# Graph attention: two of three units' logits over PSUM, and the first group's maxima taken during the node update

### What does this kernel compute?

```python
# third layer, node update
upd = silu(concat([h, aggr], -1) @ U1 + c1) @ U2 + c2
return h + upd
# fourth layer, attention: 2 heads of 64
h = (feat @ W).reshape(N, H, D)
el = sum(h * attn_l[None], -1)
er = sum(h * attn_r[None], -1)
e = leaky_relu(el[src] + er[dst], 0.2)
m = segment_max(e, dst, N)
ee = exp(e - m[dst])
s = segment_sum(ee, dst, N)
alpha = ee / s[dst]
out = segment_sum(alpha[:, :, None] * h[src], dst, N)
out = relu((out + gat_bias.reshape(1, H, D)).reshape(N, H * D))
return relu(out @ lin_W + lin_b)
```

### Which lines change?

Two parts. First, group 0's masks and maxima leave the attention phase. `update_nodes` now makes them, in round s for the source blocks of group s-2, right behind that group's logits on VectorE and behind the normalization on ScalarE; `best` lies in a tensor that both phases share, and TensorE turns it at the start of the attention phase. Second, a unit goes over PSUM unless its number is a multiple of three, two of three in place of one of two. The two PSUM buffers, the waits and the counters follow.

```diff
 update_nodes:
+        masks, minus_half = sb("masks", [P, MB, MOV * P]), sb("minus_half", [P, 1])
+        def blocks_at(s):
+            if s < 2:
+                return []
+            s0, k = GROUPS[s - 2]
+            return list(range(s0, s0 + k))
 scalar:
+                def mask(i):
+                    k = GROUPS[0][1]
+                    need(a, bestd, 2 * (i - MB + 1))
+                    a.activation(masks[:, i % MB, 0:k * P], C[:, i, 0:k * P], ACT.Identity, bias=minus_half[:],
+                                 scale=BIG).then_inc(masked, 1)
...
                         layer_norm(None, a, None, stats, root, counts, z, X[:, s0:s0 + k, :], st, mv, rs, nm, k,
                                    "a").then_inc(normed, 1)
+                    for i in blocks_at(s):
+                        mask(i)
 vector:
+                def take_best(i):
+                    k = GROUPS[0][1]
+                    v.wait_ge(masked, i + 1)
+                    for h in range(2):
+                        b = best[:, h, 0:k * P]
+                        t = masks[:, i % MB, 0:k * P]
+                        if i == 0:
+                            ins = v.tensor_scalar(b, t, logit[:, 0, i, h:h + 1], None, ALU.min)
+                        else:
+                            v.wait_ge(bestd, 2 * (i - 1) + h + 1)
+                            ins = v.scalar_tensor_tensor(b, t, logit[:, 0, i, h:h + 1], b, ALU.min, ALU.max)
+                        ins.then_inc(bestd, 1)
...
                     if s >= 2:
                         logits_of(s - 2)
+                    for i in blocks_at(s):
+                        take_best(i)
 attention:
-        best = sb("best", [P, 2, MOV * P])
+        best = tab["best"]
         def in_psum(u):
-            return u % 2 == 1
+            return u % 3 != 0
+        def in_sbuf_until(u):
+            return (u + 2) // 3
+        def in_psum_until(u):
+            return u - in_sbuf_until(u)
...
-                    pe.wait_ge(high_done, u // 2 + 1)
-                    nc.tensor.matmul(pz[:, u // 2 % 2, 0:k * P], ones3[:], low_row[:, n % 2, 0:k * P], start=False, stop=False,
+                    pe.wait_ge(high_done, in_psum_until(u) + 1)
+                    nc.tensor.matmul(pz[:, in_psum_until(u) % 2, 0:k * P], ones3[:], low_row[:, n % 2, 0:k * P], start=False, stop=False,
...
 high(u):
-                    if u < 4:
+                    if u < 3:
                         a.wait_ge(pz_begun, 2)
                     else:
-                        a.wait_ge(exps, u - 3)
+                        a.wait_ge(exps, u - 2)
...
 scalar, ahead of the units:
-                for i in range(NB):
-                    mask(0, i)
                 row(0)
                 a.wait_ge(chain, 2)
                 high(1)
+                high(2)
...
 leak(u):
-                    need(v, exps, u - 2 * LB + 1)
+                    need(v, exps, u - 3 * LB + 1)
...
 vector, ahead of the units:
-                for i in range(NB):
-                    take_best(0, i)
                 take_top(0)
-                for u in range(0, AHEAD, 2):
+                for u in range(0, AHEAD, 3):
                     leak(u)
```

More of the change, by code:

```diff
@@ L1374, in layer_norm @@
     return m
+BIG = 1e30
+MB = 4
 def update_nodes(nc, ctx, dram, tab):
@@ L1398, in update_nodes @@
         xt = sb("xt", [128, 2, MOV * P])
+        masks, minus_half = sb("masks", [P, MB, MOV * P]), sb("minus_half", [P, 1])
+        C, logit, best = tab["counts"], tab["logit"], tab["best"]
         prod = sb("prod", [P, 2, MOV, 128])
@@ L1403, in update_nodes @@
         names = ("loaded", "const", "turned", "cat", "first", "sig", "hid", "second", "chain", "stats",
-                 "root", "normed", "xturned", "xt", "heads", "heads_out", "taken")
+                 "root", "normed", "xturned", "xt", "heads", "heads_out", "taken", "masked", "best")
         loaded, const, turned, catd, first, sig, hidd, second, ch, stats, root, normed, xturned, xtd, heads, \
-            heads_out, taken = map(sem, names)
+            heads_out, taken, masked, bestd = map(sem, names)
+        def blocks_at(s):
[3 more added lines that the diff above has]
+            return list(range(s0, s0 + k))
         with nc.Block() as block:
@@ L1426, in _ @@
                 p.memset(tab["heads"][:], 1.0).then_inc(const, 1)
-                p.wait_ge(const, 3)
+                p.memset(minus_half[:], -BIG / 2).then_inc(const, 1)
+                p.wait_ge(const, 4)
                 p.affine_select(out=eye[:], in_=eye[:], compare_op=ALU.not_equal, fill=1.0, base=0,
@@ L1433, in _ @@
                 pe.wait_ge(loaded, 16 * 8)
-                pe.wait_ge(const, 4)
+                pe.wait_ge(const, 5)
                 def turn(g):
@@ L1506, in _ @@
                 a.wait_ge(loaded, 16 * 8)
-                a.wait_ge(const, 4)
+                a.wait_ge(const, 5)
+                def mask(i):
[3 more added lines that the diff above has]
+                                 scale=BIG).then_inc(masked, 1)
                 def take(g):
@@ L1542, in _ @@
                 v.wait_ge(loaded, 16 * 8)
-                v.wait_ge(const, 4)
+                v.wait_ge(const, 5)
                 n = [0]
+                def take_best(i):
[10 more added lines that the diff above has]
+                        ins.then_inc(bestd, 1)
                 def link(ins):
@@ L1590, in _ @@
                         logits_of(s - 2)
-BIG = 1e30
+                    for i in blocks_at(s):
+                        take_best(i)
 LEAK = 0.2
@@ L1716, in apart_of @@
                     p.wait_ge(row_out, n + 1)
-                    need(p, high_done, NB * (n - 1) // 2)
+                    need(p, high_done, in_psum_until(max(0, NB * (n - 1))))
                     p.tensor_tensor(apart[:, n % 2, 0:k * P], rows[:, n % 2, 0, 0:k * P], rows[:, n % 2, 1, 0:k * P],
@@ L1740, in turn_best @@
                     s0, k = GROUPS[g]
-                    pe.wait_ge(bestd, 2 * NB * (g + 1))
+                    need(pe, bestd, 2 * NB * g)
                     need(pe, row_out, 2 * g)
@@ L1847, in mask @@
                     s0, k = GROUPS[g]
-                    u = NB * g + i
+                    u = NB * (g - 1) + i
                     need(a, bestd, 2 * (u - EB + 1))
@@ L1854, in row @@
                     a.wait_ge(rowed, n + 1)
-                    need(a, leaked, (NB * (n - 1) + 1) // 2)
+                    need(a, leaked, in_sbuf_until(max(0, NB * (n - 1))))
                     need(a, apart_done, n - 1)
-                    need(a, added, NB * (n - 1) // 2)
+                    need(a, added, in_psum_until(max(0, NB * (n - 1))))
                     a.copy(rows[:, n % 2, :, 0:k * P].rearrange("p i (k d) -> p i k d", d=P),
@@ L1866, in high @@
                     a.wait_ge(apart_done, n + 1)
-                    if u < 4:
+                    if u < 3:
                         a.wait_ge(pz_begun, 2)
                     else:
-                        a.wait_ge(exps, u - 3)
-                    a.activation(pz[:, u // 2 % 2, 0:k * P], apart[:, n % 2, 0:k * P], ACT.Relu,
+                        a.wait_ge(exps, u - 2)
+                    a.activation(pz[:, in_psum_until(u) % 2, 0:k * P], apart[:, n % 2, 0:k * P], ACT.Relu,
                                  bias=el_rest[:, i, h:h + 1]).then_inc(high_done, 1)
@@ L1878, in exp @@
                     if in_psum(u):
-                        a.wait_ge(added, u // 2 + 1)
-                        ins = a.activation(e[:, q, 0:k * P], pz[:, u // 2 % 2, 0:k * P], ACT.Exp, bias=el_low[:, i, h:h + 1])
-                    else:
-                        a.wait_ge(leaked, u // 2 + 1)
-                        ins = a.activation(e[:, q, 0:k * P], leaky[:, u // 2 % LB, 0:k * P], ACT.Exp, bias=el_low[:, i, h:h + 1])
+                        a.wait_ge(added, in_psum_until(u) + 1)
+                        ins = a.activation(e[:, q, 0:k * P], pz[:, in_psum_until(u) % 2, 0:k * P], ACT.Exp, bias=el_low[:, i, h:h + 1])
+                    else:
+                        a.wait_ge(leaked, in_sbuf_until(u) + 1)
+                        ins = a.activation(e[:, q, 0:k * P], leaky[:, in_sbuf_until(u) % LB, 0:k * P], ACT.Exp, bias=el_low[:, i, h:h + 1])
                     ins.then_inc(exps, 1)
@@ L2003, in leak @@
                     v.wait_ge(row_out, n + 1)
-                    need(v, exps, u - 2 * LB + 1)
-                    v.scalar_tensor_tensor(leaky[:, u // 2 % LB, 0:k * P], rows[:, n % 2, 0, 0:k * P], el_rest[:, i, h:h + 1],
+                    need(v, exps, u - 3 * LB + 1)
+                    v.scalar_tensor_tensor(leaky[:, in_sbuf_until(u) % LB, 0:k * P], rows[:, n % 2, 0, 0:k * P], el_rest[:, i, h:h + 1],
                                            rows[:, n % 2, 1, 0:k * P], ALU.add, ALU.max).then_inc(leaked, 1)
@@ L2260, in graph_network @@
         tab["logit"] = sb("logit", [P, 2, NB, 2])
+        tab["best"] = sb("best", [P, 2, MOV * P])
         with ExitStack() as c:
```

### Where does the old version spend its time?

How to read it: one execution, slowest core, us unless ns; L and a number is a source line. 1 busy time by engine, 2 the same in 40 slices (tenths; PEclk the granted TensorE clock), 3 DMA queues, 4 the chain that set the end, 5 groups by cost and what they waited for, 6 DMA issues and landing times. The chain is left out here.

```text
span 2531.7 us, 36338 instructions
## 1 busy us (share of the span) xinstructions
PE 2084.3 (82%) x9303; PEld 1161.5 (46%) x9304; DVE 1591.0 (63%) x4038; ACT 1278.2 (50%) x1973; POOL 616.5 (24%) x633
## 2 busy tenths in 40 slices
PE   1676687989999999659999999999682787788787
PEld 1333233554555545437777777776461122222223
DVE  4999851231121212347777777777267999999996
ACT  1289991231222222235555545454253877777786
POOL 0000000000121112247777777777000000000000
PEclk9898887999999999869999999999795898898897
DMA  2600001000000000023333333334000000000000
GB/s 86 203 3 2 2 1 27 1 5 2 1 5 1 1 5 17 25 72 105 105 102 104 105 98 103 102 100 94 23 1 6 1 1 9 1 9 9 8 1 20
DMA packets 129818, 99.18 MB, mean 39 GB/s; under 512 B 77064, under 2 KB 114816, under 8 KB 129426
## 3 DMA queue, kind: packets, MB, share of 16 engines
q0 software_dynamic: 22784, 70.58, 9.8%
q1 hardware_dynamic: 103748, 23.78, 5.1%
q10 hardware_dynamic: 3150, 3.20, 0.4%
HBM read 90.21 MB, written 20.03 MB: 44 GB/s over the span
## 5 line engine op out<-in xcount | busy, mean ns | idle before, releaser
L875 PE MATMUL cv_py<-counts,part 125*128 125x500 fp8e4 (+1 forms) x2800 | 539.2, 355 | 12.8 <-DVE counts L1077 12.1
L1229 POOL DMA_INDIRECT gm_hs<-table,gm_slot x416 | 454.0, 1091 | 182.1 <-issue 100.2
L1774 PE MATMUL at_pn<-at_w,heads 125*65 125x500 f32 (+1 forms) x700 | 354.8, 620 | 95.8 <-DVE at_w L2015 95.4
L875 PEld LDWEIGHTS cv_py<-counts,part 125*128 125x128 f16 x2800 | 258.7, 98 | 289.6 <-DVE part L1114 12.5
L1261 PE MATMUL gm_pg<-gm_W,gm_hid 128*128 128x256 f32 x1664 | 389.2, 387 | 0.0
L1261 PEld LDWEIGHTS gm_pg<-gm_W,gm_hid 128*128 128x128 f32 x1664 | 309.7, 191 | 82.3 <-issue 44.5
L1294 ACT ACTIVATE gm_high<-gm_gate 128x1024 f16<-128x1024 f32 x104 | 109.9, 1057 | 270.6 <-DVE gm_gate L1329 269.0
L689 PE MATMUL cs_acc<-cs_oh_k,cs_oh_s 128*125 128x500 bf16 x547 | 176.0, 454 | 84.7 <-ACT cs_acc L726 43.0
L2015 DVE SCALAR_TENSOR_TENSOR at_w<-at_e,counts 125x500 f32<-125x500 f32 (+1 forms) x350 | 210.5, 618 | 10.2 <-ACT at_e L1880 8.3
L1971 DVE SCALAR_TENSOR_TENSOR at_best<-at_masks,logit,at_best 125x500 f32<-125x500 f32 (+1 forms) x336 | 211.7, 674 | 0.8 <-ACT at_masks L1850 0.8
L1335 DVE SCALAR_TENSOR_TENSOR gm_low<-gm_gate,gm_high 128x1024 f16<-128x1024 f32 x104 | 127.5, 1226 | 129.8 <-ACT gm_high L1294 129.8
(11 more groups left out here) (304 smaller groups left out, 2808.9 us busy)
## 6 DMA issues: line engine op xcount, KB each, us to landing
gm_attr_t<-attr_t SPq DMA_DIRECT2D x416, 32.0 KB
attr_t<-in_edge_attr_t POOLq DMA_DIRECT2D x1, 12500.0 KB
edge_all<-pairs SPq DMA_DIRECT2D x416, 1.0 KB, 1.6
gm_hs<-table,gm_slot POOLq DMA_INDIRECT x416
X<-in_x ACTq DMA_DIRECT2D x5, 625.0 KB
table<-X SPq DMA_DIRECT2D x6, 500.0 KB
out<-at_y POOLq DMA_DIRECT2D x6, 500.0 KB, 8.2
pairs<-row SPq DMA_DIRECT2D x1, 781.2 KB
```

The source lines that it names most:

```text
L875: m = nc.tensor.matmul(py[:, g % 2, h, 0:k * P], part[:, i, h * 128:(h + 1) * 128], C[:, i, s0 * P:(s0 + k) * P], start=first and n == 0, ...
L1229: p.indirect_dma_start(out=hs[:, q, j, :], out_offset=None, in_=dram["table"], in_offset=bass.IndirectOffsetOnAxis(ap=slot[:, q, j:j + 1], ...
L1774: nc.tensor.matmul(pn[:, n % 2, 0:k * P], H[:, i, n % 2, :], w[:, u % WB, 0:k * P], start=first, stop=last).then_inc(used, 1)
```

### How long did it take before?

| | |
|---|---|
| median of 3 runs | 2535.92 us |
| profiled execution, its own time | 2533.44 us |
| its span | 2531.7 us |
| granted TensorE clock, mean | 0.917 of full |
| TensorE busy | 2084.3 us (82%) |
| VectorE busy | 1591.0 us (63%) |
| ScalarE busy | 1278.2 us (50%) |

### What was expected?

VectorE was taken to set the pace in the attention phase (busy 98.53 us of 100). From 2536 us, 19 for the maxima and 27 for the PSUM part came off, giving 2490 us, range 2474 to 2509.

### Did it help?

The edit hardly moved the run time (-0.46%).

The changed kernel takes 2526.43 us, the median of 8 runs (2521.53 to 2529.98), against 2537.32 us for the kernel before in the same 8 rounds (2533.31 to 2542.06). The ratio is 0.9954, with a 95% interval of 0.9941 to 0.9967. That is 10.9 us less where I forecast 46, and outside the range of 2474 to 2509 us.

The account below looks back on a forecast made before the run.

Parts of the forecast that it names:

- Maxima, 19 us forecast: Attention phase and node update: 32 us of first-group maxima leave, about 13 us return in the last rounds; net 19 us less.
- VectorE's saving, 33 us over six groups: Six full groups: 150 leaky operations on VectorE become 100, 50 x 0.65 = 33 us off VectorE.
- Keep 27 us of 33: Six full groups: waits at bursts of table loads, row copies or normalization lose some of VectorE's 33 us; 27 remain.
- The sixth group taken like the five before: Attention phase: six full groups counted together, about 500 us, ScalarE and TensorE at about 90%, VectorE staying the longest.
- The small last group hardly changes: End of the attention phase: the small last group was expected to keep nearly its time.
- The rival named for a slower kernel: PSUM round trip exposed: 200 full units each wait 0.666 us on TensorE, 133 us, about 2630 us; slower 0.03.

### Why was the prediction wrong: the VectorE time saved was lost in waits for ScalarE?

The change is two parts. Moving the first group's maxima into the node update gave the whole gain. The other part makes the leaky logit of two of three units in PSUM (a Relu on ScalarE, an addition on TensorE) in place of one of two; it gave nothing, and cost about 6 us. With the maxima part alone the kernel took 2518.56 us (ratio 0.9925 to the kernel before); with both parts it took 2526.43 us (0.9954).

I forecast 46 us less, 19 of them from the maxima and 27 from the PSUM part, and measured 10.9. With the 27 spread evenly over the six full groups, the 35 us that are missing are about 2 of the maxima, 15 of the first five groups, 9.5 of the sixth and 9 of the small last group.

**Maxima, 19 us forecast: right within 2 us.** The step was: 32 us leave the attention phase, the gaps of a full round (3.12 and 3.00 us) hold the 5.2 us that come, and only the short last rounds grow, by 13 us. Measured: full rounds stayed at 15.82 us, but for 2.1 us more over the first two that had maxima; the end of the node update moved by 14.7 us, of which 1.2 were there before the first moved maxima ran; and the attention phase's groups began 16.8 us earlier (17.7 us with the maxima part alone).

**VectorE's saving, 33 us over six groups: nearly right.** Its busy time fell by 24.3 us in the first five full groups and 3.6 us in the sixth. Those five groups have 41.7 leaky operations less, so one was worth 24.3 / 41.7 = 0.58 us, not 0.65.

**"Keep 27 us of 33": wrong, the step that failed.** This step allowed 6 us for waits over six groups. The first five alone gained only 7.8 us (447.9 to 440.1) of the 24.3 us that VectorE saved there, since its idle time rose by 16.5 us (9.1 to 25.6). I had reckoned with engines' totals: ScalarE and TensorE were to rise to about 90% and came out at 87% and 84% over the six groups, which looked like room. But in the trace each engine works its program in order. The added Relu stands between a unit's exp and the mask that VectorE needs next, and in the attention phase VectorE waited 20.4 us for masks, against 3.0 us with one of two units over PSUM. Of the 13.7 us of these waits that fall in the first five groups, 8.4 lie within 5 us of a table load on ScalarE (1.28 us each, two of them around the square root of a group's normalization); most of the 6.6 us in the sixth do not. Putting the mask ahead of the exp, with not one instruction less, brought the five groups to 429.9 us, the waits for masks to 6.0 us and the kernel to 2510.70 us (ratio 0.9912). That shows the mask's late place as the cause of 10 of the 16.5 us. Shortening the masks from 500 to 8 columns, which leaves most of their work out and so gives another output, took 9 to 10 us of work a group off ScalarE and gained less, 7.0 us in the five groups: place in the order counted for more than load. The page "ScalarE: Activation LUTs" of the Trainium skill, section "What ACT_TABLE_LOAD costs", gives a table load as about 1283 ns, and adds a drain of about 1380 ns to a switch. The trace agrees on the load, with 1.28 us, and shows no such drain: a load starts 0.01 us after the ACTIVATE ahead of it ends, and the next one starts 0.02 us after the load.

**The sixth group taken like the five before: wrong.** The forecast treated six full groups alike. But the maxima taken during the sixth are those of the small last group, on 125 columns, so VectorE has less to do (69 us of 72 before) and ScalarE is close behind (62 us). Its 7.3 us of added work made the group 5.0 us longer (71.9 to 76.9), with ScalarE busy 90%. There the Relu's wait for the exp just ahead of it may count too. With the mask between exp and Relu, which hides that wait in half of the cases and makes the mask earlier, the group took 73.7 us; with the mask ahead of the exp, which hides nothing, it took 76.8 us. But that order also makes the exps later, so the wait is not shown as the cause. The same page and section say that ACTIVATEs back to back overlap by about 93 ns; the trace agrees roughly for neighbours that don't wait for each other (0.66 us long and 0.56 apart, or 0.68 and 0.62), and this wait takes the overlap away (0.66 us long, 0.75 apart).

**"The small last group hardly changes": wrong.** It took 62.5 us, not 53.5. On 125 columns there are no maxima left, VectorE was busy 33 of 53 us, and a leaky operation moved off it there frees nothing. Units go through Relu, TensorE's addition and exp in turn, and VectorE's waits for exps rose from 9.1 to 21.6 us.

TensorE's busy time in this group rose from 37.3 to 45.5 us, in part for the added additions and in part on a lower granted clock (0.69 for 0.75). With the products' operands in bf16 the group took 57.8 us, so about 5 us of it lie with TensorE's products. With one of two units over PSUM in the last two groups they were back at 72.2 and 52.7 us, and the kernel took 2509.78 us.

**The rival named for a slower kernel** was that the PSUM path's round trip over its two buffers becomes exposed, with 133 us of new waits on TensorE. It is not what happened: TensorE's waits for the Relu ahead of additions of 500 columns were 12.8 us in the attention phase, against 5.4 before. With bf16 products TensorE's busy time fell from 75 to 60 us in a group and the first five groups took 439.0 us against 440.1. The rival's sum also counts 13 us twice: 2536 + 133 - 52 is 2617 us and not 2630, as the 52 us already hold the 13 that return.

What is still open: of the 16.5 us of new idle time in the first five groups the mask's place gives back 10. The rest was not taken apart; in the trace of the kernel with the mask ahead of the exp VectorE waits 7.1 us for exps in these groups, about half of it within 5 us of a table load. The mask ahead of the exp and one of two units in the last two groups, each a gain over the change, were not run together.

### What carries over to other kernels?

Work moved off the busiest engine is worth its length only where that engine is still the limit and the engine that takes it has slack in its order, not only in its total. Write down, per stage, who waits for the instruction that will now stand behind the added one. Look at every stage by itself; here a rule that was applied to all seven groups helped five and cost 14 us in two. When a stretch has gaps in every round, as the node update here, look there for room: 5.2 us put into gaps of 6.1 us left a full round at 15.82 us but for 2.1 us over the first two rounds, while the last rounds, without such gaps, grew by 11.4 us.

### What did the runs show of the hardware that I had not expected?

- Halving a product's records did not halve TensorE's time. With bf16 operands a product leaves one record where an f32 product leaves two, but the granted clock stayed at 0.50 to 0.53 (the 1.2 GHz level) for the whole attention phase, where it was 0.84 to 0.96 in the full groups with f32. TensorE's busy time in a group fell only from 75 to 60 us. In both kernels the clock stood at 0.50 as the phase began, after some 20 us in which TensorE was busy for 5.5 us. With f32 products TensorE was then busy 9.9 of 10 us (1950 to 1960 us), and from 1960 to 1970 us the clock was 1.00; with bf16 it was busy 6.3 us in the same stretch, and the clock stayed at 0.50. In the full groups it was busy 65 to 79 us of each 77 to 91 with f32, and idle for about a third with bf16.
- An ACTIVATE that waits for the one just ahead on its own engine costs 0.19 us: it starts 0.75 us after an exp that another ACTIVATE follows by 0.56 us. Hiding half of these waits took ScalarE's busy time in the first five groups from 381.0 to 371.5 us. The kernel did not need it there, as the earlier mask alone gave the same gain; in the sixth group, where ScalarE was 90% busy, the group was 3.1 us shorter with it, which is not shown to be its doing.
